# Perceiver layer on eight cores: from the queries on, a core computes its own 64 tokens with all columns

## The chip, the cores and the metric

The kernel runs on the eight NeuronCores of one Trainium2 chip, all with the same program and each with its own inputs. A core has five engines with queues of their own: TensorE (PE; PEld is its weight load), VectorE (DVE), ScalarE (ACT), GpSimd (POOL) and SyncE (SP), which here issues the weight loads. The engines wait for one another through semaphores. The metric is the time of the slowest core in microseconds; lower is better.

## What is computed

Four batch items of 128 tokens with 2048 features pass through one layer of three parts. Only the frame matters here:

```python
x: (4, 128, 2048)
# 1. attention and MLP with small weights ("a", "m"): x -> residual
# 2. grouped-query attention, int4 weights of 2048 x 4096 (q), 2048 x 1024 (k, v), 4096 x 2048 (o)
w = (qw.astype(float32) - 8) * repeat(scales, 128, axis=0)
q, k = rope(norm(x) @ w_q), rope(norm(x) @ w_k);  v = norm(x) @ w_v
x = x + softmax(causal(q k^T / sqrt(128))) v @ w_o      # 32 heads, 8 key/value heads
# 3. routed low-rank layer
h = norm(x);  p = softmax(h @ router_w.T);  the two best of 16 experts, weights wt
x = x + h @ base_w.T + base_b + 0.5 * sum_e wt[e] * (h @ A.T) @ B[e].T
```

The 2048 x 2048 base weight and the 1024 x 2048 stack of the sixteen B are the float weights of the last part.

## The kernel before

Two cores share one batch item. Both do parts 1 and 2 in full, for all 128 tokens; in part 3 each computes half of the 2048 output columns (`OWN = D // HALVES = 1024`), again for all 128 tokens. There is no exchange between cores.

**Weights.** All large weights come through a ring of 24 buffers (`RING`), each a group of two tiles of 128 x 512 values of four bytes (512 KB), issued by SyncE in order (`Weights.load`, L199). A group goes into a buffer when the tiles of the group 24 before it are used, so loads run up to 24 groups ahead and across the parts. The streams are "a", "m", "g" (the int4 codes, 320 tiles) and "f" (part 3, 48 tiles: 32 of the base weight, 16 of the experts').

**Float tiles (a, m, f).** A float product is made of rounded parts: ScalarE copies a tile to its high part `WH` (L221), VectorE or GpSimd subtracts to get the low part `WL` (L230, `by_pool` says which: in "f" GpSimd has tiles 0 to 2, each third one, and each second one within `ROUTING`), and TensorE does three matmuls, x-high by WH, x-high by WL, x-low by WH (`product`, L245 to L247). There are eight WH and eight WL (`PART_SLOTS`); a high part waits until TensorE has used the tile eight before it.

**Attention (g).** Twenty sets of 16 tiles: v, v, k, k, eight q, eight o (`SETS`). The code tiles are the stationary operand, read as fp8, and the tokens' high and low parts in f16 are the moving one (`XH`, `XL`; for o the context's `CH`, `CL`): two matmuls of 128 columns for each of the four 128-blocks of a tile (L1704, L1705). The products carry their scales on 128 input rows, so they can't add up in PSUM: each goes to 128 columns of a bank and is scaled from there. The work goes in pairs of tiles, 160 in all. Of a pair, two blocks of each tile go to a "vector bank", where VectorE scales and adds them into `acc` or `acc_o`, 128x128 at a time (L1427, four a pair); the other two go to a "scalar bank", where ScalarE scales them to a buffer `z` (L1602, four a pair; every eighth pair VectorE does it in one step, L1439), and GpSimd adds `z` to the accumulator, 128x512 (L1378). There are seven `z` (`ZB`) and three banks of either kind (`NB`). The accumulator of a set starts from the zero-point term (`zero`), has four columns of blocks for sums and two spare ones, and GpSimd's `merge` (L1383) puts these together. Each of GpSimd's adds waits for the one before it into the same place. In the first pairs of o nothing is added (`FIRST`), the last two are left to TensorE's turn of the output (`LAST`, L1800).

After a q set VectorE makes the rotary products `QC`, `QS` (L1489, L1490), and the softmax of a head group follows in pieces hooked between later pairs: scores (L1743 to L1747), row maximum (L1504), exponent, normalisation (L1512), turn, values, the context's parts (L1517). An engine meets its hooks in the fixed order of `run`.

**Part 3 (f).** Norm (L280, L287), turn of x, its parts `XH`, `XL` (L1902), router products beside the first eight tiles, 20 small routing steps on VectorE from tile 15 on, two per tile (`ROUTE_AT`, `PER_TILE`), the expert rows `ET` turned and split (L1965), then the expert tiles. `own` gathers residual, bias and, at the end, the two PSUM banks (L1983), and is stored in two pieces.

Of the kernel before, what the change touches and what calls it, by code (L numbers as in the profile page):

```python
# [25 lines left out]
OWN = D // HALVES  # L26
# [4 lines left out]
ROUTING = (16, 28)  # L31
# [47 lines left out]
F_BLOCKS = OWN // NT  # L79
# [168 lines left out]


class Norm:  # L250


    def __init__(self, s, arena, R, rows, stats, taken=False):

        self.R, self.rows, self.stats, self.taken = R, rows, stats, taken
# [9 lines left out]
    def pool(self, eng):  # L265

        eng.memset(self.nhalf[:, :], -0.5).then_inc(self.rstd_steps, 1)
        eng.wait_ge(self.var_done, 1)
        eng.tensor_scalar(self.veps[:, :], self.mv[:, 1:2], EPS, None, ALU.add).then_inc(self.rstd_steps, 1)
        eng.wait_ge(self.rstd_steps, 2)  # L270
        eng.tensor_tensor(self.rstd[:, :], self.veps[:, :], self.nhalf[:, :], ALU.pow).then_inc(self.rstd_steps, 1)

    def moments(self, eng, loaded=None):
# [6 lines left out]
        eng.bn_aggr(self.mv[:, :], self.stats[:, :, :].rearrange("p c s -> p (c s)")).then_inc(self.var_done, 1)  # L280

    def scale(self, eng):
        eng.wait_ge(self.var_done, 1)
        eng.wait_ge(self.rstd_steps, 3)
        for c in range(4):
            cols = slice(c * NT, (c + 1) * NT)
            eng.tensor_scalar(self.rows[:, cols], self.R[:, cols], self.mv[:, 0:1], self.rstd[:, 0:1],  # L287
                              ALU.subtract, ALU.mult).then_inc(self.scaled, 1)


def turn_chunk(eng, dst, src, ident, c, done):

    for k in range(4):
        mm = eng.transpose(dst[:, k * P:(k + 1) * P], src[:, (4 * c + k) * P:(4 * c + k + 1) * P], ident[:, :])
# [9 lines left out]
def blocks4(ap):  # L304
    return ap.rearrange("p (c t) -> p c t", c=4)

# [790 lines left out]
def grouped_query_attention(nc, env, t):  # L1097
# [11 lines left out]
    V_TOP = 16384.0  # L1109
    R, ident, st = env["R"], env["ident"], env["weights"]  # L1110
# [9 lines left out]
    with ExitStack() as ctx:  # L1120
# [11 lines left out]
        CS = ar.sb("CS", [P, P])  # L1132
# [5 lines left out]
        acc_o = ar.sb("acc_o", [P, 16, P])  # L1138
# [4 lines left out]
        QC = [ar.sb(f"QC{n}", [P, REP, P]) for n in range(3)]  # L1143
        QS = [ar.sb(f"QS{n}", [P, REP, P]) for n in range(3)]
# [6 lines left out]
        E = ar.sb("E", [P, REP, P])  # L1151
        PT = ar.sb("PT", [P, REP, P])
        CH = [ar.sb(f"CH{n}", [P, REP, P], F16) for n in range(CB)]
        CL = [low.sb(f"CL{n}", [P, REP, P], F16) for n in range(CB)]
        nmax = ar.sb("nmax", [P, 2, REP])
        rsum = ar.sb("rsum", [P, REP])
        rinv = ar.sb("rinv", [P, REP])
# [18 lines left out]
        y_dve = s.sem("y_for_vector")  # L1176
        summed = s.sem("summed")
# [39 lines left out]
        VECTOR_BANKS, SCALAR_BANKS = banks[0:NB], banks[NB:2 * NB]  # L1217

        score_bank, value_bank = banks[2 * NB:]

        x_banks = [banks[n] for n in (0, 5, 6, 7)]
        PAIRS = G_TILES // 2
        SET_PAIRS = KD // 2
        turn_of_pair, turn_of_zero, turns = {}, {}, []
        for n in range(len(SETS)):
            if n in zero_order:
                turn_of_zero[n] = len(turns)
                turns.append(("zero", n))
            for p in range(SET_PAIRS * n, SET_PAIRS * (n + 1)):
                turn_of_pair[p] = len(turns)  # L1230
                turns.append(("pair", p))

        def vector_bank(p):
            return VECTOR_BANKS[p % NB]

        def scalar_bank(turn):
            return SCALAR_BANKS[turn % NB]
# [12 lines left out]
        def by_vector(p):  # L1250
            return p % SET_PAIRS in Z_VECTOR and p not in FIRST
# [6 lines left out]
        def free_scalar_bank(pe, turn):  # L1258

            if turn >= NB:  # L1260
                kind, n = turns[turn - NB]
                if kind == "zero":
                    pe.wait_ge(zero_copied, zero_order[n] + 1)
                else:
                    wait_z(pe, n)
# [66 lines left out]
        bc = lambda ap: ap.unsqueeze(1).broadcast_to([ap.shape[0], REP, P])  # L1332
# [3 lines left out]
        def _(sp):  # L1336
            for dst, src in ((flat(rt[:, :, :]), t["g_rope"]), (mask[:, :], t["causal"]),
# [875 lines left out]
```

## Time and profile before

| | us |
|---|---|
| timed runs, median (range) | 515.65 (515.0 to 515.98) |
| profiled execution, span of the slowest core | 516.4 |
| spans of the eight cores | 505.9 to 516.4 |
| busy PE, PEld | 415.7, 363.5 |
| busy DVE, POOL, ACT | 422.7, 311.8, 302.5 |
| parts 1 and 2 up to the first query pair | about 242 |
| query and output sets | about 207 |
| part 3, from its first norm step | 60.6 |

Busy time is a sum over stages with different limits, so it is read stage by stage. The page's slices show VectorE at 9 tenths or more through most of the second half, and the DMA engines too, until the last layer, in which nothing is loaded. Busy TensorE in this profile includes matmuls in the pipeline, so the distance between the starts of two matmuls tells more than their duration.

### The profile page before, as it was taken

What the parts mean: (1) busy time and instruction counts of PE and PEld (TensorE: products, weight loads), DVE (VectorE), ACT (ScalarE), POOL (GpSimd) and SP (SyncE); (2) the same over time, 40 slices, a digit from 0 to 9 for tenths busy, and PEclk for the clock granted to TensorE, in tenths of its full rate; (3) what the DMA queues carried; (4) which work ended last, traced back from release to release, by engine and by line L of the source; (5) the groups of instructions that cost most, each with busy time, mean ns of one, the idle gap of its engine ahead of it and who ended that gap; (6) DMA issues with size and microseconds to landing.
All of it is one profiled execution on the core that took longest, in us unless ns stands there. A gap on an engine that the chain in (4) does not pass through costs nothing. (4 is left out here: it accounts for less than half of the span.)

```text
span 516.4 us, 11314 instructions; the slowest of 8 cores (505.9 to 516.4 us)
## 1 busy us (share of the span) xinstructions
PE 415.7 (81%) x3969; PEld 363.5 (70%) x3969; DVE 422.7 (82%) x999; ACT 302.5 (59%) x896; POOL 311.8 (60%) x260
## 2 busy tenths in 40 slices
PE   2859891777899258997989989788989999759786
PEld 2838681755688258887978878777887887648574
DVE  2877639457855986789999999999999999876996
ACT  0445651447656114766666677677787886454761
POOL 0353006564432515887877887877797899743752
PEclk9969897789887667887668799999999999978989
DMA  7999920157864048999979999989999999990001
GB/s 178 341 343 309 325 87 0 23 154 232 278 218 159 0 106 283 284 342 339 302 269 305 331 316 308 326 284 304 328 321 337 341 312 329 349 329 37 1 0 43
DMA packets 37725, 122.26 MB, mean 237 GB/s; under 512 B 7442, under 2 KB 7954, under 8 KB 37412
## 3 DMA queue, kind: packets, MB, share of 16 engines
q1 hardware_dynamic: 34434, 120.45, 71.7%
q10 hardware_dynamic: 3234, 1.09, 1.0%
q8 instruction: 32, 0.52, 0.5%
q14 instruction: 25, 0.20, 0.2%
HBM read 120.99 MB, written 0.52 MB: 235 GB/s over the span
## 5 line engine op out<-in xcount | busy, mean ns | idle before, releaser
L1704 PE MATMUL g_bank<-g_low_XH,ring 128*128 128x128 f16 x768 | 107.5, 239 | 13.7 <-DVE g_low_acc L1427 12.9
L230 POOL TENSOR_TENSOR WL<-ring,WH 128x512 fp32r<-128x512 f32 x54 | 75.1, 1404 | 68.4 <-ACT WH L221 68.3
L1427 DVE SCALAR_TENSOR_TENSOR g_low_acc<-g_bank,g_low_ST,g_low_acc 128x128 f32<-128x128 f32 x380 | 102.2, 339 | 9.4 <-PE g_bank L1705 7.7
L1705 PE MATMUL g_bank<-g_low_XL,ring 128*128 128x128 f16 x768 | 107.6, 240 | 0.0
L1704 PEld LDWEIGHTS g_bank<-g_low_XH,ring 128*128 128x128 fp8e4 x768 | 82.7, 108 | 19.7 <-issue 16.2
L1705 PEld LDWEIGHTS g_bank<-g_low_XL,ring 128*128 128x128 fp8e4 x768 | 83.4, 109 | 1.5 <-issue 1.3
L221 ACT ACTIVATE WH<-ring 128x512 fp32r<-128x512 f32 x116 | 68.1, 626 | 24.9 <-PE f_bank L247 14.1
L230 DVE TENSOR_TENSOR WL<-ring,WH 128x512 fp32r<-128x512 f32 x62 | 58.2, 968 | 26.4 <-ACT WH L221 26.1
L1378 POOL TENSOR_TENSOR g_low_acc<-g_low_acc,g_z 128x512 f32<-128x512 f32 (+1 forms) x54 | 67.8, 1255 | 13.9 <-ACT g_z L1602 7.0
L1704 PE MATMUL g_bank<-g_CH,ring 128*128 128x128 f16 x512 | 62.1, 219 | 6.4 <-DVE g_low_acc L1427 2.0
L1427 DVE SCALAR_TENSOR_TENSOR g_acc_o<-g_bank,g_low_STO,g_acc_o 128x128 f32<-128x128 f32 x248 | 66.3, 342 | 0.1
L1705 PE MATMUL g_bank<-g_low_CL,ring 128*128 128x128 f16 x512 | 61.9, 219 | 0.6 <-issue 0.6
L1602 ACT ACTIVATE g_z<-g_bank,g_low_ST 128x128 f32<-128x128 f32 x176 | 50.1, 402 | 16.5 <-PE g_bank L1705 16.3
L1378 POOL TENSOR_TENSOR g_low_acc<-g_low_acc,g_low_z 128x512 f32<-128x512 f32 (+1 forms) x40 | 51.7, 1293 | 12.9 <-ACT g_low_z L1602 6.9
L1704 PEld LDWEIGHTS g_bank<-g_CH,ring 128*128 128x128 fp8e4 x512 | 49.6, 98 | 13.9 <-issue 10.2
L1705 PEld LDWEIGHTS g_bank<-g_low_CL,ring 128*128 128x128 fp8e4 x512 | 50.0, 98 | 2.3 <-issue 2.1
L1378 POOL TENSOR_TENSOR g_acc_o<-g_acc_o,g_z 128x512 f32<-128x512 f32 x34 | 44.3, 1309 | 8.0 <-ACT g_z L1602 3.2
L1602 ACT ACTIVATE g_low_z<-g_bank,g_low_ST 128x128 f32<-128x128 f32 x132 | 37.6, 396 | 16.5 <-PE g_bank L1705 16.4
L1602 ACT ACTIVATE g_z<-g_bank,g_low_STO 128x128 f32<-128x128 f32 x128 | 35.9, 418 | 10.4 <-PE g_bank L1705 10.4
L1378 POOL TENSOR_TENSOR g_acc_o<-g_acc_o,g_low_z 128x512 f32<-128x512 f32 x26 | 33.8, 1305 | 4.2 <-ACT g_low_z L1602 1.7
L1602 ACT ACTIVATE g_low_z<-g_bank,g_low_STO 128x128 f32<-128x128 f32 x92 | 26.1, 415 | 6.8 <-PE g_bank L1705 6.8
L301 PE MATMUL a_bank<-identity 128*128 128x128 f32 x168 | 23.7, 297 | 5.7 <-DMA identity<-in_ident 5.7
(345 smaller groups left out, 908.9 us busy)
## 6 DMA issues: line engine op xcount, KB each, us to landing
ring<-in_g_stream SPq DMA_DIRECT2D x160, 512.0 KB, 7.5
ring<-in_m_stream SPq DMA_DIRECT2D x26, 512.0 KB, 19.2
ring<-in_f_stream SPq DMA_DIRECT2D x24, 512.0 KB, 18.6
ring<-in_a_stream SPq DMA_DIRECT2D x8, 512.0 KB, 15.4
residual<-in_x SPq DMA_DIRECT2D x4, 256.0 KB, 5.3
early<-in_a_read SPq DMA_DIRECT2D x1, 1024.0 KB, 12.3
early<-in_m_read SPq DMA_DIRECT2D x1, 1024.0 KB, 6.0
early<-in_g_scale_rows SPq DMA_DIRECT2D x1, 768.0 KB, 6.5
```

What stands on the lines that cost most here:

```text
L221: eng.activation(self.WH[n % PART_SLOTS][:, :], self.tile(name, t), ACT.Copy).then_inc(self.hi_done, 1)
L230: eng.tensor_tensor(self.WL[n % PART_SLOTS][:, :], self.tile(name, t), f32(self.WH[n % PART_SLOTS][:, :]), ALU.subtract).then_inc(self.lo_ ...
L301: eng.matmul(bank[:, 0:P], ident[:, :], ident[:, :], start=True, stop=True)
L1378: pool.tensor_tensor(dst, dst, src, ALU.add).then_inc(z_added, 1)
L1427: dve.scalar_tensor_tensor(out=dst, in0=src, scalar=scale, in1=dst, op0=ALU.mult, op1=ALU.add)\
L1602: last = act.activation(dst, bank[:, (2 * e + j) * P:(2 * e + j + 1) * P], ACT.Copy, scale=scale)
L1704: pe.matmul(y, codes[:, c], high, start=True, stop=False)
L1705: mm = pe.matmul(y, codes[:, c], low, start=False, stop=True)
```

## The change

From the q sets on, a core handles only its own 64 tokens (`OWN = P // HALVES = 64`), and in part 3 all 2048 columns. The host orders the tokens of an item so that the core's own 64 stand first, with mask and rotary tables in the same order; keys and values are still made for all 128.

- q and o pairs: the moving operand has 64 columns, so all eight blocks of a pair fill one bank of 512. VectorE scales the whole bank in one step (`whole_pair`), and GpSimd adds all of `z` (128x512), for each pair. ScalarE has no part in them. v and k pairs are as before, but all six banks now rotate in one order (`bank_of`, `free_bank`).
- Rotary products, softmax, context and output of a head group have half the tokens; two heads share 128 rows of the scores.
- Part 3: x's high parts (64 tokens) and low parts (64 tokens) stand beside each other as one stationary operand `XHL`, and a tile takes two matmuls (`joint_product`): the sum for the high rows and the one for the low rows lie in the two halves of a bank's partitions and are added at the end (`copy_low`, `finish`). There are 96 tiles, 4 blocks of 16 and 4 of 8; `ROUTING` is (22, 42), and the routing has 21 steps, one per tile. The bias is added in four pieces into the residual.

The core of the diff:

```diff
-OWN = D // HALVES
+OWN = P // HALVES
-ROUTING = (16, 28)
+ROUTING = (22, 42)
-F_BLOCKS = OWN // NT
+F_BLOCKS = D // NT
+    def joint_product(self, eng, name, t, xhl, bank, first, last):
+        wh, wl = self.wait_parts(eng, name, t)
+        eng.matmul(bank[:, :], xhl, wh[:, :], start=first, stop=False)
+        eng.matmul(bank[:, :], xhl, wl[:, :], start=False, stop=last).then_inc(self.used, 1)
...
+            def whole_pair(n, k0, p):
...
+                dve.wait_ge(st.codes_used, 2 * p + 2)
+                if p >= ZB:
+                    dve.wait_ge(z_added, added_after[p - ZB])
...
+                dve.tensor_tensor(by_block(dst), by_block(bank_of("whole", p)[:, :]),
+                                  scales.unsqueeze(2).broadcast_to([P, 8, OWN]), ALU.mult).then_inc(z_done_dve, 1)
...
+                if n in order and p >= KV_PAIRS:
+                    if k == 0:
+                        pool.wait_ge(zero_copied, zero_order[n] + 1)
+                    else:
+                        pool.wait_ge(z_added, added_after[p - 1])
+                    dst = flat(acc[order[n] % 2][:, 0:4, :])
...
+            def finish(n):
+                st.wait_used(dve, "f", BASE + (n + 1) * KE - 1)
+                dve.tensor_tensor(R[mine, columns(n)], R[mine, columns(n)], banks[4 + n][mine, :], ALU.add).then_inc(high_added, 1)
+                dve.wait_ge(high_added, n + 1)
+                dve.wait_ge(low_copied, n + 1)
+                dve.tensor_tensor(R[mine, columns(n)], R[mine, columns(n)], lows[n % 2][:, :], ALU.add).then_inc(out_added, 1)
```

VectorE in the second query set, before (L1427 are the scale-and-add steps, L1439 the scaling of a scalar bank, L1489 and L1490 the rotary products, L1504 and L1506 the row maximum):

```order
L1427 SCALAR_TENSOR_TENSOR g_low_acc_1797<-g_bank,g_low_ST,g_low_acc_1797 128x128 x12
L1439 TENSOR_TENSOR g_z_1803<-g_bank,g_low_ST 128x512
L1427 SCALAR_TENSOR_TENSOR g_low_acc_1797<-g_bank,g_low_ST,g_low_acc_1797 128x128 x4
L1489 TENSOR_TENSOR g_QC_1810<-g_low_acc_1798,g_rope 128x512
L1490 TENSOR_TENSOR g_QS_1813<-g_low_acc_1798,g_rope 128x512
L1427 SCALAR_TENSOR_TENSOR g_low_acc_1797<-g_bank,g_low_ST,g_low_acc_1797 128x128 x4
```

and after, at the same place:

```order
L1445 TENSOR_TENSOR g_low_z_1803<-g_bank,g_low_ST 128x512
L1445 TENSOR_TENSOR g_low_z_1804<-g_bank,g_low_ST 128x512
L1445 TENSOR_TENSOR g_z_1805<-g_bank,g_low_ST 128x512
L1445 TENSOR_TENSOR g_z_1806<-g_bank,g_low_ST 128x512
L1523 TENSOR_TENSOR g_QC_1812<-g_low_acc_1800,g_rope 128x256
L1524 TENSOR_TENSOR g_QS_1815<-g_low_acc_1800,g_rope 128x256
```

Each pair has one VectorE step in place of four or five, and the rotary products have half the size.

GpSimd over the end of one set and the start of the next query set, before (L1383 is the merge):

```order
L1378 TENSOR_TENSOR g_low_acc_1797<-g_low_acc_1797,g_z_1804 128x512
L1383 TENSOR_TENSOR g_low_acc_1797<-g_low_acc_1797 128x256
L1378 TENSOR_TENSOR g_low_acc_1798<-g_low_acc_1798,g_z_1805 128x256
L1378 TENSOR_TENSOR g_low_acc_1798<-g_low_acc_1798,g_z_1806 128x512
L1378 TENSOR_TENSOR g_low_acc_1798<-g_low_acc_1798,g_low_z_1800 128x512
```

and after:

```order
L1400 TENSOR_TENSOR g_low_acc_1799<-g_low_acc_1799,g_z_1806 128x512
L1406 TENSOR_TENSOR g_low_acc_1799<-g_low_acc_1799 128x256
L1400 TENSOR_TENSOR g_low_acc_1800<-g_low_acc_1800,g_z_1807 128x512
L1400 TENSOR_TENSOR g_low_acc_1800<-g_low_acc_1800,g_z_1808 128x512
L1400 TENSOR_TENSOR g_low_acc_1800<-g_low_acc_1800,g_low_z_1802 128x512
```

The number of adds is the same; the first of a query set is now as large as the others.

VectorE in the routing of part 3, before (L230 is a low part, the others are routing steps):

```order
L230 TENSOR_TENSOR WL_64<-ring,WH_56 128x512
L1921 TENSOR_SCALAR f_one_8887<-f_key,f_small 128x16
L1936 SCALAR_TENSOR_TENSOR f_probs<-f_one_8887,f_probs 128x16
L1917 TENSOR_REDUCE f_small<-f_probs 128x1
L1918 SCALAR_TENSOR_TENSOR f_key<-f_probs,f_small,f_iota 128x16
L230 TENSOR_TENSOR WL_58<-ring,WH_50 128x512
```

and after:

```order
L230 TENSOR_TENSOR WL_62<-ring,WH_54 128x512
L1981 SCALAR_TENSOR_TENSOR f_probs<-f_one_7232,f_probs 64x16
L1961 TENSOR_REDUCE f_small<-f_probs 64x1
L230 TENSOR_TENSOR WL_64<-ring,WH_56 128x512
L1962 SCALAR_TENSOR_TENSOR f_key<-f_probs,f_small,f_iota 64x16
L1964 TENSOR_REDUCE f_small<-f_key 64x1
```

Two routing steps stand between two low parts of VectorE, not four.

## Rows read from the trace of the kernel before

**Rows 1.** The slowest core: its span and mean granted clock.
```profile
core 0: 516.4 us, clock 0.872
```

**Rows 2.** Stretches: us, busy PE, PEld, DVE, ACT, POOL; clock, DMA share, GB/s.
```profile
248.20:358.20 110.00, 96.15 (x1195) 87.53 (x1193) 106.23 (x304) 75.48 (x277) 89.36 (x74) 0.88 0.94 302
358.20:449.00 90.80, 81.27 (x1146) 70.69 (x1144) 88.68 (x298) 69.52 (x263) 78.57 (x61) 1.00 1.00 330
...
455.80:465.80 10.00, 7.39 (x34) 6.24 (x35) 8.87 (x11) 7.58 (x13) 6.27 (x7) 0.67 0.94 317
465.80:477.30 11.50, 11.50 (x59) 9.94 (x58) 7.07 (x11) 5.69 (x9) 3.89 (x3) 0.86 0.05 18
477.30:491.70 14.40, 10.26 (x42) 7.30 (x40) 13.09 (x26) 9.14 (x17) 9.32 (x7) 1.00 0.00 1
```

**Rows 3.** Groups by form, 241 to 452 us: busy us, mean ns, idle before.
```profile
L1427 DVE SCALAR_TENSOR_TENSOR g_low_acc<-g_bank,g_low_ST,g_low_acc 128x128 f32<-128x128 f32 x265 | 71.5, 338 | 2.3 <-PE g_bank L1705 2.2
...
L1439 DVE TENSOR_TENSOR g_low_z<-g_bank,g_low_ST 128x512 f32<-128x512 f32 x4 | 2.7, 680 | 0.0
```

**Rows 4.** Timeline of GpSimd: start, us, instructions.
```profile
198.79 2.69 POOL L1378 TENSOR_TENSOR g_low_acc<-g_low_acc,g_low_z 128x512 f32<-128x512 f32 x2 [1.69 <-ACT g_low_z L1602]
...
248.16 0.73 POOL L1383 TENSOR_TENSOR g_low_acc<-g_low_acc 128x256 f32<-128x256 f32 x1
...
355.18 2.94 POOL L1378 TENSOR_TENSOR g_low_acc<-g_low_acc,g_z 128x512 f32<-128x512 f32 x2
358.19 0.73 POOL L1383 TENSOR_TENSOR g_low_acc<-g_low_acc 128x256 f32<-128x256 f32 x1
360.32 1.28 POOL L1378 TENSOR_TENSOR g_acc_o<-g_acc_o,g_z 128x512 f32<-128x512 f32 x1 [1.40 <-ACT g_z L1602]
...
428.62 5.33 POOL L1378 TENSOR_TENSOR g_acc_o<-g_acc_o,g_z 128x512 f32<-128x512 f32 x4
...
447.71 1.27 POOL L1378 TENSOR_TENSOR g_acc_o<-g_acc_o,g_z 128x512 f32<-128x512 f32 x1
```

**Rows 5.** Timeline of TensorE.
```profile
342.71 0.23 PE L1704 MATMUL g_bank<-g_low_XH,ring 128*128 128x128 f16 x1 [0.72 <-ACT g_low_z L1602]
...
343.11 0.22 PE L1705 MATMUL g_bank<-g_low_XL,ring 128*128 128x128 f16 x1
...
465.63 0.63 PE L246 MATMUL f_bank<-WL,f_XH 128*128 128x512 f32 x1
466.06 0.63 PE L247 MATMUL f_bank<-WH,f_XL 128*128 128x512 f32 x1
```

**Rows 6.** The stretch of the query and output pairs; the loads of the ring.
```profile
241.80:443.50 201.70, 179.20 (x2362) 160.16 (x2362) 197.50 (x607) 146.91 (x543) 167.73 (x134) 0.92 0.97 315
...
414.77 34.76 SPq L199 DMA_DIRECT2D ring<-in_f_stream  x24
```

**Rows 7.** Timeline of VectorE in the last layer.
```profile
455.84 0.26 DVE L280 BATCH_NORM_AGGREGATE f_ln_mv<-row_stats 128x2 f32<-128x24 f32 x1 [1.03 <-PEq L142]
...
463.39 2.47 DVE L1902 TENSOR_TENSOR f_XL<-f_bank,f_XH 128x512 fp32r<-128x512 f32 x4
465.78 3.56 DVE L230 TENSOR_TENSOR WL<-ring,WH 128x512 fp32r<-128x512 f32 x4
...
482.24 1.66 DVE L230 TENSOR_TENSOR WL<-ring,WH 128x512 fp32r<-128x512 f32 x1
...
486.70 0.69 DVE L230 TENSOR_TENSOR WL<-ring,WH 128x512 fp32r<-128x512 f32 x1
...
500.95 9.29 DVE L230 TENSOR_TENSOR WL<-ring,WH 128x512 fp32r<-128x512 f32 x8
...
512.69 0.69 DVE L1983 TENSOR_TENSOR f_own<-f_own,f_bank 128x512 f32<-128x512 f32 x1 [1.85 <-PE f_bank L247]
```

**Rows 8.** Timelines of GpSimd and of ScalarE in the last layer.
```profile
494.82 2.28 POOL L230 TENSOR_TENSOR WL<-ring,WH 128x512 fp32r<-128x512 f32 x1 [4.37 <-ACT WH L221]
...
478.33 5.93 ACT L221 ACTIVATE WH<-ring 128x512 fp32r<-128x512 f32 x10
```

More of the change, by code:

```diff
@@ L1223, in grouped_query_attention, with bank_of @@
         SET_PAIRS = KD // 2
-        turn_of_pair, turn_of_zero, turns = {}, {}, []
+        KV_PAIRS = SET_PAIRS * sum(1 for m, _ in SETS if m in "vk")
+        turn_of, turns = {}, []
         for n in range(len(SETS)):
             if n in zero_order:
-                turn_of_zero[n] = len(turns)
                 turns.append(("zero", n))
             for p in range(SET_PAIRS * n, SET_PAIRS * (n + 1)):
[L1230 to L1237, printed above, removed]
+                turns += [("vector", p), ("scalar", p)] if p < KV_PAIRS else [("whole", p)]
+        for at, x in enumerate(turns):
+            turn_of[x] = at
+        def bank_of(kind, n):
+            return banks[turn_of[kind, n] % UNITS]
         def sums_until(tile):
@@ L1694, in pair @@
                         if n in order:
-                            if n == 0 and half == 0 and k % 4 == 0:
-                                pe.wait_ge(x_low, k // 4 + 1)
-                            high, low = XH[:, k, :], XL[:, k, :]
+                            high, low = XH[:, k, 0:OWN], XL[:, k, 0:OWN]
                         else:
@@ L1700, in pair @@
                             high, low = CH[i % CB][:, o_tile(k)[0], :], CL[i % CB][:, o_tile(k)[0], :]
+                        codes = st.codes(2 * p + e)
+                        for j in range(4):
+                            c, y = slice(j * P, (j + 1) * P), bank[:, (4 * e + j) * OWN:(4 * e + j + 1) * OWN]
+                            pe.matmul(y, codes[:, c], high, start=True, stop=False)
+                            mm = pe.matmul(y, codes[:, c], low, start=False, stop=True)
+                    mm.then_inc(st.codes_used, 2)
+                    return
+                for half in range(2):
+                    kind = ("vector", "scalar")[half]
+                    bank = bank_of(kind, p)
+                    free_bank(pe, kind, p)
+                    for e in range(2):
+                        k = k0 + e
+                        if n == 0 and half == 0 and k % 4 == 0:
+                            pe.wait_ge(x_low, k // 4 + 1)
+                        high, low = XH[:, k, :], XL[:, k, :]
                         codes = st.codes(2 * p + e)
@@ L1795, in turn_output @@
                         parts = [acc_o[:, 4 * n + j, :]]
-                        if half and j >= 2:
+                        if half:
                             wait_z(pe, PAIRS - 1)
-                            parts += [z[p % ZB][:, n % 2, j - 2, :] for p in LAST]
+                            at = (4 * (n % 2) + j) * OWN
+                            parts += [z[p % ZB][:, :, :, :].rearrange("p a b n -> p (a b n)")[:, at:at + OWN] for p in LAST]
                         for at, part in enumerate(parts):
-                            mm = pe.matmul(out_bank(n)[:, j * P:(j + 1) * P], part, ident[:, :], start=at == 0,
+                            mm = pe.matmul(out_bank(n)[own, j * P:(j + 1) * P], part, ident[:, :], start=at == 0,
                                            stop=at == len(parts) - 1)
@@ L1927, in _ @@
             routing = [
-                lambda: dve.tensor_copy(res[:, :], banks[6][:, 0:AR]),
-                lambda: dve.tensor_tensor(res[:, :], res[:, :], banks[6][:, AR:2 * AR], ALU.add),
+                lambda: dve.tensor_copy(parts[:, :], banks[0][other, 0:2 * AR]),
+                lambda: dve.tensor_tensor(parts[:, :], parts[:, :], banks[0][mine, 0:2 * AR], ALU.add),
+                lambda: dve.tensor_tensor(res[:, :], parts[:, 0:AR], parts[:, AR:2 * AR], ALU.add),
                 lambda: dve.tensor_reduce(nmax, logits, AXX, ALU.max, negate=True),
@@ L2182, in _layouts, with _by_half @@
+def _by_half(common, half):
+    order = _order(half)
+    causal = np.where(np.tril(np.ones((P, P))) > 0, 0.0, -3e38).astype(np.float32)[order][:, order]
+    return {"causal": causal, "g_causal": np.tile(causal[:OWN], (P // OWN, 1)),
+            "g_rope": common["g_rope"][:, :, order].reshape(P, -1)}
 def _layouts(i):
-    common = {**_xattn_layout(i), **_gqa_layout(i)}
+    common = {**_xattn_layout(i), **_gqa_layout(i), **_ffn_layout(i)}
     router = np.concatenate([np.asarray(i["L0_ffn_A"]), np.asarray(i["L0_ffn_router_w"])], 0).T
```

354 lines of the change are left out of this document (187 added, 167 removed).

## The prediction

> **What bounds the kernel now.** I read the cores first: core 0 has the longest span, 516.4 us, and is the one followed here [rows 1]. The timed median is 515.65; I make the sum against the 516.4 of the profiled execution and take 0.7 off at the end.
>
> Then the busy times by stretch [rows 2]. The change starts at the queries. Ahead of it nothing changes but the rotation of six PSUM banks in the v and k sets, so the trace up to 248.2 us stands. Behind it there are three stretches: the query sets (110.0 us), the output sets (90.8 us), and the last layer from 455.8 us on.
>
> In the query sets VectorE is busy 106.2 of 110.0 us and GpSimd 89.4. In the output sets VectorE has 88.7 of 90.8 and GpSimd 78.6. VectorE is first in line, but GpSimd stands close behind, and the change doesn't touch the number of its adds. The groups by form [rows 3] show the load: per pair of tiles four VectorE scale-and-add steps of 0.34 us, and on GpSimd one 128x512 add of 1.28 us [rows 4], plus a merge per set.
>
> GpSimd's own pace has to be read from starts, not durations. Each query add waits for the one before it into the same accumulator. Two undisturbed ones take 2.69 us from 198.79 on, the second's duration is 1.27, so they start 1.42 apart. In the output sets one add in four is free of that wait: four take 5.33 from 428.62 on, 1.35 from start to start [rows 4].
>
> TensorE is no bound there: at the full clock its matmuls start 56 ns apart (342.71 to 343.11 holds seven steps), 0.9 us for the 16 of a pair [rows 5]. Weights stream at 0.97 of the DMA engines' time and 315 GB/s between the first query pair and the last output pair [rows 6].
>
> In the last layer every 128x512 weight tile is split by ScalarE (high part) and by VectorE or GpSimd (low part). While VectorE is full, eight low parts take 9.29 us, and with GpSimd's share they are 12 tiles: 1.16 us per VectorE low part, 0.77 us a tile [rows 7]. One low part alone is 0.68 us; it reads 1.7 when a GpSimd one is under way, and GpSimd's, 1.3 alone, reads up to 2.28 when VectorE has an instruction with two SBUF inputs running [rows 7, 8]. The two engines exclude each other there. VectorE operations with a PSUM input stay at 0.68 (L1439) [rows 3]. No weight stream stands behind this stage now: DMA is at 0.05 and less after 465.8 us [rows 2], since the ring of 24 holds the whole stream.
>
> **The change part by part.** Queries and outputs, 128 pairs:
> - VectorE: four steps of 0.34 become one 128x512 scaling with a PSUM input, 0.68 [rows 3]. Eight pairs are 5.4 us a set, with rope, softmax and context steps some 9 to 10. VectorE is no longer the bound. ScalarE loses its four scalings a pair.
> - TensorE: still 16 matmuls a pair, now of 64 columns. At the full clock I take at most the 56 ns of now. No row has this size with these weights; half the columns would give 28. Either is under GpSimd's pace.
> - GpSimd: the first pair of a query set is now a full 128x512 add too. A set is seven steps of 1.42, 1.35 from the last add to the merge, 0.7 for the merge (two adds from 355.18, the merge at 358.19 [rows 4]): 12.0 us, eight sets 95.9. Rope (two operations) and the normalisation have two SBUF inputs and stand in the way of an add, now at half the size; I give each 0.2 us, 4.5 in all, so 100.4. The last merge ahead of the queries starts at 248.16 and the last of the queries at 358.19, 110.0 us. Gain 9.6.
> - Outputs: 60 adds (two pairs write first, two are left to TensorE) by 1.37, between the two paces, are 82.2, with the last duration and 2 us for such collisions 85.2, against 360.32 to 448.98, 88.7 [rows 4]. Gain 3.5. The turn of the output gets eight more matmuls of 128 columns, against stationary blocks of half the columns: nothing.
>
> So the first half of the change gives 13.1 us. What is late next is GpSimd's chain. Its bounds: without any collision 19.6 us; with GpSimd as often kept waiting as now, 6.
>
> The weight stream: 315 GB/s at a share of 0.97 [rows 6] means 1.62 us for the 512 KB of a pair at full use. The ring holds 24 pairs; I take 20 of them as loaded when the queries begin. The other 108 of the 128 need 175 us, and the chain takes 186. It stays covered.
>
> The last layer: 96 tiles, not 48, for the same 128 columns of stationary operand (64 tokens' high parts beside 64 tokens' low parts).
> - Head, 455.84 to the first VectorE low part at 465.78, 9.9 us: the four low parts of x have half the elements, 2.47 becomes some 1.5. 8.9.
> - Tiles 0 to 14: eight low parts on VectorE by 1.16, 9.3.
> - Tiles 15 to 41, with the routing: 15 low parts by 1.16, 17.4, and 21 small steps. The 20 steps of now lie in a stretch in which VectorE is busy 13.1 us, of which four low parts take 3.7 [rows 2, 7]: 9.4. With the waits for GpSimd and one more step 10.5. Together 27.9.
> - Tiles 42 to 95: 36 low parts by 1.16, 41.8. VectorE also gets four bias additions (two SBUF inputs, 1.16 each, 4.6), two low parts of the expert rows (0.4 each), and twice a pair of additions that finish a block (0.68 and 1.16). Together 50.9.
> - Tail: the last product (two matmuls, 0.43), ScalarE's copy beside the first addition, the second addition: 1.9.
>
> Sum 98.9, against 57.5 from 455.84 to 513.38 [rows 7]. Cost 41.4. TensorE's two matmuls a tile take half of 2 x 0.43 at the full clock (465.63 to 466.06 is one at the low clock [rows 5]), 0.43 us, and hide under this. ScalarE's high parts start 0.53 to 0.59 apart when nothing holds them (ten in 5.93) [rows 8], and are hidden too. Bounds: 36 if VectorE and GpSimd collide less than in that stretch; 48 if TensorE runs at the low clock for a part of it, where the two make 0.86 a tile.
>
> The stream of the last layer no longer fits the ring: 24 groups more. Its last group of now is issued by 449.5 (24 issues in 34.76 us from 414.77 [rows 6]) and has landed by about 466, where the DMA share falls from 0.94 to 0.05 [rows 2]. If the engines never rest, 24 more by 1.62 end at 505. The last low part is due at 540. Hidden. Only the iota and bias transfers, now queued behind a fuller stream, could be late for the routing step that waits for both; they have some 20 us.
>
> 516.4 - 13.1 + 41.4 = 544.7, less 0.7: **544 us**, slower by 5.5%.
>
> **A rule weighed against the rows.** First the row: at the full clock matmuls with a new 128x128 weight load each start 56 ns apart [rows 5], so a load of these weights takes no longer than that. The Trainium skill, TensorE: Matmul & The Clock Gate, section LDWEIGHTS, puts a load at its columns over 1.2 GHz, whatever moves through: an estimate of 107 ns for 128 columns. By that rule alone the 64-column matmuls would gain nothing, 128 pairs of 16 would take 218 us against 201.7 of now, and the sum would be 31 us higher than mine. The rows speak against it at the full clock.
>
> **The rivals.**
> A. TensorE becomes the bound. With half the columns it works less of the time, and the clock may fall: it stands at 0.67 in the ten us from 455.8, where TensorE is busy 7.4 of them [rows 2]. At the low level 512 columns take 0.43 us [rows 5], so 128 take 107 ns. If loads set this pace, 128 pairs of 16 take 219 us against 201.7 of now [rows 6], 17 us lost and not 13 gained, and 7 more in the last layer: 582 us. Against it: at 107 ns TensorE would be busy all the time, and at 64 columns the pace may be half of it. 0.10.
> B. The other side: VectorE and GpSimd collide little in the last layer, and ScalarE sets the pace. 96 tiles by 0.59 are 56.6, with head, copies and tail 72, 15 more than now. With the largest gain before it, 19.6, the time is 511. This decides below 0.6 us a tile; the rows show 0.77, and 0.68-us low parts reading 1.7. 0.06.
> C. The gain in the queries doesn't come: VectorE waits for the merge with its scalings queued behind it, and GpSimd starves. VectorE then has six pairs scaled ahead, 8 us of adds, so this needs waits of more than that. 557 us. 0.08.
>
> **How the numbers follow.** Forecast 0.74, A 0.10, B 0.06, C 0.08, and 0.02 for the rest. The forecast's own bounds are 516.4 - 19.6 + 36 - 0.7 = 532 and 516.4 - 6 + 48 - 0.7 = 558; C lies inside. Range 532 to 558. About 0.2% is what a measurement of this kernel can tell from no change. Faster is B and a little more, 0.07; same 0.01; slower 0.92.
>
> **What would show it.** After: GpSimd at over 0.9 busy in the query and output sets, merges 12 to 13 us apart, VectorE under 0.8 there; the last layer's first BN aggregate near 443 and its span some 100 us with VectorE at 0.97 or more. Query matmuls 107 ns apart would mean A, a last layer under 80 us B, merges still 13.8 apart C. I would be wrong if the additions of z on GpSimd ran faster than 1.3 us once VectorE is freed.

## The result, and the profile after

The kernel after takes **543.62 us** (median of four runs, 542.88 to 544.48), the kernel before, on the same chip, 515.82 (515.0 to 519.93). The ratio is 1.0526, with a 95% interval of 1.0471 to 1.0582: slower, by about as much as forecast (544). The total hides misses that cancel, so the stages are read one by one.

The profiled execution of after, to be read beside [rows 1]: core 0, which the prediction followed, core 7, the slowest, and the medians of the two dies.

```profile
core 0: 535.6 us, clock 0.822
core 7: 542.7 us, clock 0.785
die 0 (median of its cores): 537.4 us, clock 0.819
die 1 (median of its cores): 538.3 us, clock 0.804
```

The stretches of core 7, with the columns of [rows 2]: us, busy PE, PEld, DVE, ACT, POOL; clock, DMA share, GB/s. They are the queries, the outputs, the gap behind them, and the last layer. Core 7 is the one followed in this section.

```profile
251.00:350.40 99.40, 72.46 (x1262) 68.09 (x1263) 82.28 (x118) 12.58 (x39) 89.25 (x73) 0.71 0.99 324
350.40:433.00 82.60, 57.67 (x989) 47.41 (x987) 50.33 (x86) 5.35 (x20) 76.15 (x61) 0.73 1.01 327
433.00:447.00 14.00, 6.00 (x53) 5.76 (x51) 4.43 (x7) 0.00 (x0) 0.00 (x0) 0.87 0.99 339
447.00:540.00 93.00, 69.02 (x244) 45.15 (x244) 85.61 (x104) 60.03 (x109) 60.32 (x40) 0.85 0.61 194
```

VectorE falls from 0.97 of the query stretch to 0.83 and from 0.98 of the outputs to 0.61. GpSimd leads at 0.90 and 0.92. The third line is new in kind: 14 us in which GpSimd and ScalarE do nothing, VectorE 4.4 us, and only the DMA engines are full.

So that one core's luck doesn't enter, here are five points in time, each as the median over the eight cores, and the differences between neighbours: GpSimd's merge ahead of the first query set, its last query merge, its last add, the first BN aggregate of the last layer, and the end of VectorE.

| stretch | before | after | difference | forecast (core 0) |
|---|---|---|---|---|
| up to the first merge | 243.2 | 242.8 | -0.4 | 0 |
| queries | 106.7 | 99.4 | -7.3 | -9.6 |
| outputs, to the last add | 89.9 | 81.4 | -8.5 | -3.5 |
| last add to BN aggregate | 9.3 | 18.8 | +9.5 | 0 |
| last layer | 58.5 | 92.6 | +34.1 | +41.4 |
| sum | 507.6 | 535.0 | +27.4 | +28.3 |

**Queries and outputs.** GpSimd's timeline (start, us, instructions) in the last two query sets and the start of the outputs:

```profile
326.59 0.73 POOL L1406 TENSOR_TENSOR g_low_acc<-g_low_acc 128x256 f32<-128x256 f32 x1
327.27 5.49 POOL L1400 TENSOR_TENSOR g_low_acc<-g_low_acc,g_z 128x512 f32<-128x512 f32 x4
332.91 4.10 POOL L1400 TENSOR_TENSOR g_low_acc<-g_low_acc,g_low_z 128x512 f32<-128x512 f32 x3
337.15 1.27 POOL L1400 TENSOR_TENSOR g_low_acc<-g_low_acc,g_z 128x512 f32<-128x512 f32 x1
338.50 0.73 POOL L1406 TENSOR_TENSOR g_low_acc<-g_low_acc 128x256 f32<-128x256 f32 x1
...
351.10 1.26 POOL L1400 TENSOR_TENSOR g_acc_o<-g_acc_o,g_z 128x512 f32<-128x512 f32 x1
...
431.61 1.26 POOL L1400 TENSOR_TENSOR g_acc_o<-g_acc_o,g_z 128x512 f32<-128x512 f32 x1
```

No idle time stands before any of these query adds, and the merges are 11.9 us apart (326.59 to 338.50), six times running. The first query set takes 15.7 us and the second 12.2. In the first one GpSimd also has an addition for the keys, for which it waits and which is no part of the chain:

```profile
262.70 1.27 POOL L1411 TENSOR_TENSOR g_KT<-g_KT,g_turn 128x512 f32<-128x512 f32 x1 [1.33 <-DVE g_turn L1532]
```

The outputs take 81.8 us from the first add's start to the last one's end (351.10 to 432.87).

**The gap.** VectorE's timeline from the turn of the output into the last layer, idle time and its releaser in brackets:

```profile
432.30 0.68 DVE L1575 TENSOR_TENSOR residual<-residual,g_bank 64x512 f32<-64x512 f32 x1 [5.42 <-PE g_bank L1842]
...
439.64 1.27 DVE L1578 BATCH_NORM_STATS2 row_stats<-residual 64x6 f32<-64x512 f32 x2
447.20 0.26 DVE L286 BATCH_NORM_AGGREGATE f_ln_mv<-row_stats 64x2 f32<-64x24 f32 x1 [6.29 <-PEq L142]
448.53 1.91 DVE L293 TENSOR_SCALAR hidden<-residual,f_ln_mv,f_ln_rstd 64x512 f32<-64x512 f32 x4 [1.07 <-POOL f_ln_rstd L277]
450.36 1.48 DVE L1944 TENSOR_TENSOR f_AB<-early,f_AB 128x1280 fp32r<-128x1280 f32 x1
451.77 1.40 DVE L1948 TENSOR_TENSOR f_XHL<-f_bank,f_XHL 128x256 fp32r<-128x256 f32 x4
453.09 2.48 DVE L230 TENSOR_TENSOR WL<-ring,WH 128x512 fp32r<-128x512 f32 x4
```

VectorE has all statistics at 440.91 and starts the last layer at 447.20; before, the same wait was 1.03 us [rows 7]. The named releaser is the barrier between the stages, which says only that some engine came late. SyncE's queue in the same time shows which one:

```profile
379.28 28.78 SPq L199 DMA_DIRECT2D ring<-in_g_stream  x18
408.11 37.98 SPq L199 DMA_DIRECT2D ring<-in_f_stream  x24
447.15 0.58 SPq L1925 DMA_DIRECT2D f_iota<-in_iota  x1
```

SyncE issues the 24 groups of the last layer's weights until 446.09 and only then reaches the barrier. Before, that row ended at 449.53 on core 0 [rows 6], ahead of the statistics of that core (454.8). The issues are hardly slower by themselves (37.98 us in place of 34.76); what hid them now ends sooner. Core 7 is a mild case, since its last add comes late: the median over the eight cores of the wait between statistics and last layer is 10.2 us, against 1.03 before.

**The last layer.** The groups by form from 447 to 540 us (busy, mean ns, idle before):

```profile
L230 DVE TENSOR_TENSOR WL<-ring,WH 128x512 fp32r<-128x512 f32 x59 | 61.1, 1079 | 5.1 <-ACT WH L221 5.1
L230 POOL TENSOR_TENSOR WL<-ring,WH 128x512 fp32r<-128x512 f32 x37 | 59.4, 1619 | 27.8 <-ACT WH L221 27.8
L221 ACT ACTIVATE WH<-ring 128x512 fp32r<-128x512 f32 x96 | 55.3, 625 | 25.5 <-PE f_bank L253 25.0
L252 PE MATMUL f_bank<-WH,f_XHL 128*128 128x512 f32 x64 | 30.8, 481 | 15.8 <-DVE WL L230 10.4 <-POOL WL L230 5.3
```

TensorE waits for low parts, ScalarE waits for TensorE's release of the buffers, and the low parts wait for each other: a mean of 1.08 us on VectorE, where one alone takes 0.68 [rows 7]. From 491 us on, each low part of VectorE reads either 0.67 to 0.68 or 1.74 to 1.79, and nothing between. Its timeline late in the stage, where the bias additions show the same two sizes, and GpSimd's rows of the same time:

```profile
511.71 0.67 DVE L230 TENSOR_TENSOR WL<-ring,WH 128x512 fp32r<-128x512 f32 x1
512.31 1.76 DVE L1954 TENSOR_TENSOR residual<-residual,f_bias 64x512 f32<-64x512 f32 x1
514.00 0.67 DVE L230 TENSOR_TENSOR WL<-ring,WH 128x512 fp32r<-128x512 f32 x1
514.60 0.67 DVE L1954 TENSOR_TENSOR residual<-residual,f_bias 64x512 f32<-64x512 f32 x1
515.20 9.91 DVE L230 TENSOR_TENSOR WL<-ring,WH 128x512 fp32r<-128x512 f32 x9
```

```profile
512.05 1.47 POOL L230 TENSOR_TENSOR WL<-ring,WH 128x512 fp32r<-128x512 f32 x1 [2.08 <-ACT WH L221]
514.91 1.52 POOL L230 TENSOR_TENSOR WL<-ring,WH 128x512 fp32r<-128x512 f32 x1 [1.39 <-ACT WH L221]
```

GpSimd's low part of 512.05 is under way until 513.52 when VectorE's addition of 512.31 begins: that one takes 1.76 us and ends 0.55 us behind GpSimd. The addition of 514.60 began ahead of GpSimd's of 514.91 and takes 0.67; here GpSimd's is the longer one, 1.52 where its shortest takes 1.26. It is so throughout. On the eight cores, from 44 us behind the start of the layer on, all 106 long low parts of VectorE (over 1.6 us) began with a GpSimd one under way that had 0.3 us or more to go, and of the 179 short ones three did.

**TensorE's clock and its spacing.** The granted clock in the query stretch is 0.71, against 0.88 before, and TensorE is busy for 72.5 of 99.4 us, against 96.2 of 110.0 [rows 2]. Matmuls of 64 columns at the full level (the granted clock from 425.4 to 425.9 is 1.00), and at the low one (0.50 from 405.7 to 406.3):

```profile
425.61 0.19 PE L1729 MATMUL g_bank<-g_low_CL,ring 128*128 128x64 f16 x1
425.64 0.19 PE L1728 MATMUL g_bank<-g_CH,ring 128*128 128x64 f16 x1
425.67 0.19 PE L1729 MATMUL g_bank<-g_low_CL,ring 128*128 128x64 f16 x1
```

```profile
406.13 0.24 PE L1729 MATMUL g_bank<-g_low_CL,ring 128*128 128x64 f16 x1
406.19 0.24 PE L1728 MATMUL g_bank<-g_CH,ring 128*128 128x64 f16 x1
406.24 0.24 PE L1729 MATMUL g_bank<-g_low_CL,ring 128*128 128x64 f16 x1
```

They start 29 ns apart at 2.4 GHz (425.51 to 425.87 holds twelve steps, 30 ns) and 53 to 54 at 1.2 GHz. Sixteen make 0.5 or 0.9 us, both under GpSimd's 1.42. The clock did fall, as rival A said, but its price of 107 ns didn't come.

### The profile page after: what moved, and what is told of

The parts are those of the page before. It is cut to its first block and busy times, and to the rows that moved or that the text cites. A ratio compares the mean times of both kernels' runs of the same rounds, so it can differ in the third digit from the quotient of the medians.

```text
span 542.7 us, 10434 instructions; the slowest of 8 cores (534.2 to 542.7 us)
## 1 busy us (share of the span) xinstructions
PE 391.9 (72%) x3937; PEld 331.8 (61%) x3937; DVE 398.6 (73%) x640; ACT 200.4 (37%) x465; POOL 339.2 (63%) x277
## 5 line engine op out<-in xcount | busy, mean ns | idle before, releaser
L230 POOL TENSOR_TENSOR WL<-ring,WH 128x512 fp32r<-128x512 f32 x71 | 105.2, 1494 | 73.2 <-ACT WH L221 73.0
L230 DVE TENSOR_TENSOR WL<-ring,WH 128x512 fp32r<-128x512 f32 x93 | 93.7, 1043 | 24.9 <-ACT WH L221 24.7
L1728 PE MATMUL g_bank<-g_CH,ring 128*128 128x64 f16 x512 | 44.4, 213 | 11.5 <-DMA ring<-in_g_stream 6.8
L1728 PE MATMUL g_bank<-g_low_XH,ring 128*128 128x64 f16 x512 | 45.1, 215 | 10.3 <-DVE g_z L1445 5.3
L1729 PE MATMUL g_bank<-g_low_XL,ring 128*128 128x64 f16 x512 | 45.0, 215 | 0.0
L1729 PE MATMUL g_bank<-g_low_CL,ring 128*128 128x64 f16 x512 | 44.3, 213 | 0.0
L1729 PEld LDWEIGHTS g_bank<-g_low_XL,ring 128*128 128x128 fp8e4 x512 | 42.0, 113 | 1.0 <-issue 0.3
L252 PE MATMUL f_bank<-WH,f_XHL 128*128 128x512 f32 x64 | 30.8, 481 | 15.8 <-DVE WL L230 10.4
L1465 DVE SCALAR_TENSOR_TENSOR g_low_acc<-g_bank,g_low_ST,g_low_acc 128x128 f32<-128x128 f32 x124 | 33.3, 342 | 7.1 <-PE g_bank L1745 7.1
L1744 PE MATMUL g_bank<-g_low_XH,ring 128*128 128x128 f16 x256 | 35.8, 243 | 3.7 <-DVE g_low_acc L1465 3.7
L1745 PE MATMUL g_bank<-g_low_XL,ring 128*128 128x128 f16 x256 | 35.8, 243 | 0.0
```

What stands on the lines that cost most here:

```text
L230: eng.tensor_tensor(self.WL[n % PART_SLOTS][:, :], self.tile(name, t), f32(self.WH[n % PART_SLOTS][:, :]), ALU.subtract).then_inc(self.lo_ ...
L252: eng.matmul(bank[:, :], xhl, wh[:, :], start=first, stop=False)
L1465: dve.scalar_tensor_tensor(out=dst, in0=src, scalar=scale, in1=dst, op0=ALU.mult, op1=ALU.add)\
L1728: pe.matmul(y, codes[:, c], high, start=True, stop=False)
L1729: mm = pe.matmul(y, codes[:, c], low, start=False, stop=True)
L1744: pe.matmul(y, codes[:, c], high, start=True, stop=False)
```

## The experiments

All runs stand beside runs of the kernel before on the same chip. The medians of the kernel before lie between 515.44 and 517.15 us in the groups of runs, so a difference between two groups is uncertain by some 2 us. Diffs are against the kernel after where nothing else is said.

**e1: the attention of the change with the last layer of before.** The stage of part 3, its constants and its helpers are the old ones; attention keeps 64 tokens. The second 64 tokens' output isn't computed.

```diff
-OWN = P // HALVES
+OWN = D // HALVES
-ROUTING = (22, 42)
+ROUTING = (16, 28)
-F_BLOCKS = D // NT
+F_BLOCKS = OWN // NT
...
+    OWN = P // HALVES
```

> The half of the change in the query and output sets alone, with the last layer of before (128 tokens, 1024 columns, 48 tiles). Left out: the attention of the second 64 tokens of a core, so those rows reach the last layer unfinished; its work is that of before. My theory: GpSimd's chain of adds paces both kinds of sets (11.9 us a query set), which takes 18 us off up to the last add, and the end of the stage gives some 8 of them back, since SyncE is still issuing loads: about 507 us, faster by 9. Rival: the gain up to the last add arrives in full, 498 us.

Measured: 507.69 us, ratio 0.9851 (0.9809 to 0.9893), 7.8 us under the 515.44 of before. By medians of the cores the queries take 99.2 us and the outputs 81.3, as in the whole change, and the last add to the aggregate 17.4.

**e2: the last layer of the change with the attention of before.**

```diff
-        QC = [ar.sb(f"QC{n}", [P, REP, OWN]) for n in range(3)]
+        QC = [ar.sb(f"QC{n}", [P, REP, P]) for n in range(3)]
...
-            def whole_pair(n, k0, p):
...
-                if p >= KV_PAIRS:
-                    whole_pair(n, k0, p)
-                    return
```

> The attention of before (all 128 tokens, own 64 first) with the last layer of the change (64 tokens, 96 tiles). My theory: the last layer costs 35 to 41 us more whatever stands before it: 551 to 557 us, and the two halves add up to the whole change (e1 and this one, with their signs, give 28). Rival: the last layer is slow only because the weight stream is behind after the faster attention; then it costs less here, under 545 us.

Measured: 550.77 us, ratio 1.0694 (1.0649 to 1.0738), 35.3 us over before. The last layer takes 92.3 us. The halves add up: -7.8 + 35.3 = 27.5, and the whole change costs 27.8, so they don't act on each other by more than these numbers can tell. The attention half gives back 8 of its 16 us of gain before the last layer has begun (17.4 us from the last add to the aggregate in e1, 9.3 before).

**e3: all low parts of the last layer on VectorE, tiles 0 to 2 apart.**

```diff
-        if name == "f" and ROUTING[0] <= t < ROUTING[1]:
-            return t % 2 == 0
+        if name == "f":
+            return t < POOL_FIRST[name]
```

> The changed kernel, with every low part of the last layer from tile 3 on given to VectorE; GpSimd keeps tiles 0 to 2. My theory: the two engines exclude each other, so a low part on GpSimd costs 1.25 us of both and one on VectorE 0.61; the layer is then 93 x 0.61 and some 12 us of small steps, 16 to 18 us less: about 526 us. Rival: VectorE is simply full, and more tiles on it make it later: 93 x 1.04 (its mean now) in place of 62, over 555 us.

Measured: 529.21 us, ratio 1.0284 (1.0235 to 1.0332), 14.4 less than after, a little short of the 16 to 18 expected. The last layer takes 79.9 us, 12.7 less. VectorE does 93 low parts in less busy time than its 59 in after; its group by form, and a row of its timeline:

```profile
L230 DVE TENSOR_TENSOR WL<-ring,WH 128x512 fp32r<-128x512 f32 x93 | 58.7, 679 | 5.0 <-ACT WH L221 4.9
```

```profile
479.04 15.13 DVE L230 TENSOR_TENSOR WL<-ring,WH 128x512 fp32r<-128x512 f32 x25
```

25 in 15.13 is 0.61 a tile. So GpSimd's help made the stage slower.

**e10: the other way, every second low part on GpSimd.**

```diff
-        if name == "f" and ROUTING[0] <= t < ROUTING[1]:
+        if name == "f" and t >= 3:
             return t % 2 == 0
```

> The changed kernel with every second low part of the last layer on GpSimd, in all of it and not only in the routing. If VectorE and GpSimd exclude each other in these steps, GpSimd's longer turn (about 1.25 us against 0.6) costs more the more tiles it has: two tiles take 1.85, 0.93 us a tile against 0.77 to 0.87 now, so the last layer is 6 to 12 us longer and the time 549 to 555. If the two only work side by side and the split of a third is what leaves VectorE the bound, an even split makes it shorter: VectorE has 48 in place of 59 low parts, some 11 by 1.2 fewer, the time 530 to 536.

Measured: 552.44 us, ratio 1.069 (1.0633 to 1.0747). The last layer is 97.0 us, 4.4 more than after, which is less than the 6 to 12 expected; the rest of the 9 us lies ahead of it, where nothing was changed. Both engines' low parts are longer (450 to 540 us):

```profile
L230 POOL TENSOR_TENSOR WL<-ring,WH 128x512 fp32r<-128x512 f32 x49 | 81.5, 1693 | 9.4 <-ACT WH L221 9.1
L230 DVE TENSOR_TENSOR WL<-ring,WH 128x512 fp32r<-128x512 f32 x44 | 60.0, 1403 | 6.3 <-ACT WH L221 6.3
```

VectorE's mean goes 679, 1079, 1403 ns as GpSimd has none, a third and half of the low parts. With e3, and with the rows of both engines above, this shows mutual exclusion and not a shortage of VectorE. By the Trainium skill, SBUF — State Buffer, section Who interferes with whom, a VectorE instruction with two SBUF inputs contends with a GpSimd instruction that reads SBUF, and the pair of ports is an exclusive lock. The trace agrees: VectorE's instruction takes 0.67 or 1.76 us, by whether GpSimd's is already under way.

**e4: fewer weight groups issued ahead of the barrier.** In the attention stage SyncE issues only 12 of the 24 groups of the last layer, the others in the stage itself.

```diff
-    def load(self, eng, name):
+    def load(self, eng, name, ahead=RING):
...
-        until = min(end + RING, len(self.freed))
+        until = min(end + ahead, len(self.freed))
...
-            st.load(sp, "g")
+            st.load(sp, "g", 12)
```

> The changed kernel, with only 12 groups of the last layer's stream issued within the attention stage and the others at the head of the last layer. My theory: the last layer starts 6 us late (VectorE done at 440.9, first step at 447.2) because SyncE is held at its issues by the full DMA queue, and the stages end together; with 12 fewer issues there it is free in time: about 537.5 us, and the last layer's first step 6 us earlier. Rival: the wait is for something else, or the later issues cost what is won: 543 to 545 us.

Measured: 534.86 us, ratio 1.0378 (1.0335 to 1.0421), 8.8 less than after. SyncE and VectorE on core 7:

```profile
404.02 18.76 SPq L199 DMA_DIRECT2D ring<-in_f_stream  x12
436.35 0.59 SPq L1925 DMA_DIRECT2D f_iota<-in_iota  x1
```

```profile
434.10 1.27 DVE L1578 BATCH_NORM_STATS2 row_stats<-residual 64x6 f32<-64x512 f32 x2
436.40 0.26 DVE L286 BATCH_NORM_AGGREGATE f_ln_mv<-row_stats 64x2 f32<-64x24 f32 x1 [1.02 <-PEq L142]
```

The wait at the barrier is 1.02 us again, on this core and in the median of the eight, and from the last add to the aggregate it is 10.1 us in the median, against 18.8. SyncE, busy with its issues, was the late engine. The issues that were put off cost nothing that shows: the last layer takes 92.8 us, against 92.6.

**e5: what sets the pace of queries and outputs?** GpSimd's add is left out for every second of their pairs, so the sums of those pairs are missing from the result.

```diff
+        SKIPPED = [p for p in range(KV_PAIRS, PAIRS) if p % 2 and p not in LAST]
...
-            count += p not in FIRST and p not in LAST
+            count += p not in FIRST and p not in LAST and p not in SKIPPED
...
-                if p in FIRST or p in LAST:
+                if p in FIRST or p in LAST or p in SKIPPED:
```

> The changed kernel; left out: GpSimd's add of every second query and output pair (the scaled blocks of those pairs are not summed). My theory of the attention half: GpSimd's chain is the pace, and the weight stream, at 1.6 us a pair of tiles at full use, stands just behind it. Then the query sets get shorter (the ring's 20 loaded pairs are used up, the last merge 10 us or more earlier), the output sets run at the stream's pace, and the last pair comes at most 5 us earlier than now; the time is 538 to 543 us. Rival: the chain alone sets the time; half of its 120 adds of 1.4 us fall away, and the time drops by 40 us or more, to about 500 us.

Measured: 543.35 us, ratio 1.0502 (1.0465 to 1.054), the time of after. The queries shrink from 99.4 to 73.8 us, so GpSimd's chain does set their pace. But TensorE's last output matmul starts at 419.5 in the median, against 420.9: all but 1.4 us of what was won is lost again before it. TensorE's waits from 245 to 425 us on core 2 (us in total, times, longest), and the stretches:

```profile
PE g_bank L1729 <- DMA ring<-in_g_stream: 34.5, 46, 2.3
```

```profile
245.00:316.00 71.00, 55.99 (x1086) 51.93 (x1084) 59.30 (x102) 10.93 (x33) 45.90 (x39) 0.84 0.99 323
316.00:425.00 109.00, 78.19 (x1170) 62.19 (x1169) 57.50 (x100) 6.66 (x26) 38.74 (x31) 0.67 0.99 324
```

The weights come at 323 and 324 GB/s in both stretches, as in after (324 and 327), though the engines do less. In after the same wait is already there, 6.8 us in the outputs:

```profile
PE g_bank L1728 <- DMA ring<-in_g_stream: 6.8, 9, 1.9
```

So the weight stream is next, right behind the chain. In this kernel faster adds alone would gain next to nothing.

**e6: e3 and e4 together.**

> The changed kernel with both e3 and e4. My theory: the exclusion of VectorE and GpSimd in the last layer (14 us) and SyncE's wait at the stage's end (9 us) are separate costs and add up: 520 us, which is still slower than before. Rival: with the last layer faster, the late loads bind and the sum doesn't arrive: 526 us or more.

Measured: 522.47 us, ratio 1.0099 (1.0069 to 1.013). The gains of 14.4 and 8.8 make 23.2, and 21.2 came; the difference is no more than groups of runs differ by.

**e7: the kernel before with the low parts of its last layer on VectorE**, the edit of e3.

> The kernel before, with the low parts of the last layer from tile 3 on given to VectorE. My theory: the exclusion costs there too, in the routing stretch and the tail, but TensorE's 0.70 us a tile is the floor: the last layer of 57.5 us becomes some 51, the time about 510 us. Rival: TensorE covers it already; 515 us.

Measured: 511.12 us, ratio 0.9882 (0.9828 to 0.9936). The last layer goes from 58.5 to 52.0 us.

**e8: the kernel before with both edits.**

> The kernel before with e3's low parts and e4's 12 groups. SyncE's issues were not late there (the first step of the last layer stood at 455.8, VectorE's last step of the stage at 454.8), so my theory gives no more than 1 us over e7: about 509 us. Rival: the same wait is hidden there as well, and it gains as much as e4 did, 9 us: 501 us.

Measured: 512.94 us, ratio 0.9903 (0.9868 to 0.9938), no better than e7. Before, nothing waits for SyncE at that barrier, so there is nothing to win there; my expectation of 509 was too low.

**e9: the kernel before with the low parts of all three float streams on VectorE**, the first tiles of each apart.

```diff
-        if name == "f" and ROUTING[0] <= t < ROUTING[1]:
-            return t % 2 == 0
-        return t < POOL_FIRST[name] or t % 3 == 2
+        return t < POOL_FIRST[name]
```

> The kernel before with VectorE making the low parts of all three float streams, the first tiles of each apart. If the low parts of the last layer alone gave the gain of e7 and the middle stage (the MLP) is not held by VectorE, the time is that of e7, 508 to 512 us. If VectorE with 0.68 us a low part is the bound of the MLP too (its other work there on top), the stage gets longer and the time is over 514. If VectorE and GpSimd hinder each other in the MLP as in the last layer, it is under 507.

Measured: **506.9 us**, ratio 0.9799 (0.9743 to 0.9855), the fastest kernel of this study, and ahead of both that it began with. Its last layer is that of e7 (52.0 us); the first matmul of the attention stage starts at 186.9 in the median, not 191.5. Up to 190 us VectorE's low parts have a mean of 687 ns (52 of them), where the kernel before has 966 (34 of them). So the two engines hinder each other in parts 1 and 2 as well.

**e11: the kernel after with the edits of e4 and e9.**

> The changed kernel with both mends (at most 12 weight groups of the last layer issued in the attention stage, low parts on VectorE) and, in the first two streams too, the low parts on VectorE, the first tiles apart. If the gain of e9 over e7 lies in those two streams (the first query-stage matmul 4.5 us earlier in the median of the cores), it comes here too and the time is that of e6 less 4 to 5 us, 517 to 519: even with every mend the changed kernel stays behind the kernel before with one. If e9 gained by chance or by something else, it is 522.

Measured: 518.84 us, ratio 1.0025 (0.9986 to 1.0064): the time of before, and 12 us behind e9. (The stage that the expectation names by the queries is the attention stage; its first matmul is at 186.6.) Between these two, each with its mends, the change is seen clean: the aggregate of the last layer comes at 429.8 and not 445.7, 15.9 us sooner, and the last layer takes 80.3 and not 52.0 us, 28.3 more.

## Why the prediction came out

By its own steps:

- **What bounds the kernel: held.** VectorE gives up first place in the queries to GpSimd, at the pace read from starts: 11.9 us a set, where the prediction had 12.0 and 4.5 us of collisions on top in all. 99.4 us came for 100.4, in part by luck: the last six sets have no such collision (six by 11.9), and the first two take 4.1 us more than that pace, mostly in the first, where the addition for the keys (L1411) and the wait for it stand, which the sum had not. Core 0 of before, on which it leaned, was long in this stretch (110.0, the median core 106.7), so the gain of 9.6 is 7.3 by medians. Rival C (merges still 13.8 apart) is out.
- **The output sets: the term was undersized.** 3.5 us of gain were forecast, 85.2 us from the first add to the end of the last; it is 81.8. The pace was right: the 59 steps from the first of the 60 adds to the last take 80.5 us (351.10 to 431.61), 1.36 each, for 1.37. But the sum has 60 steps and the last add's duration, one step too many, and the 2 us for collisions didn't come. With 88.7 before that is 6.9 like for like, and 8.5 by the medians.
- **"The turn of the output: nothing" and the barrier behind it: wrong.** This is the step that failed. 9.5 us were lost there. By the medians the turn with its additions and statistics, from the end of the last add on, grew only from 6.6 to 7.4 us; the wait at the barrier behind it grew from 1.03 to 10.2, and that is SyncE's issues. The prediction looked at when those groups land, and found them hidden; it didn't ask what stands behind the issues in SyncE's queue, though two of its own numbers were at odds: issues through at 449.5 and the first step of the last layer near 443. e4 takes 8.7 of the 9.5 away.
- **"It stays covered" held by less than it said.** It took 175 us of stream against 186 of chain. The chain took 182 (251.00 to 432.87), the DMA engines were at 0.99 and 1.01, and TensorE waited 6.8 us for weights. e5 shows that the margin is gone. The two misses belong together: in the full stream each issue of SyncE is held, 24 in 37.98 us.
- **The last layer: right mechanism, oversized, 92.3 for 98.9** on core 7. The head is 5.9 us, forecast 8.9: the four norm steps take 1.91 and not 4.87 us. Tiles 0 to 14 are 11.0 (9.3), 15 to 41 are 27.3 (27.9), 42 to 95 are 45.3 (50.9), since a VectorE low part costs 1.03 there and not 1.16, (45.3 less 8.3 for the other steps) / 36. The tail is 2.8 (1.9). Rival B is out: 0.6 us a tile, its point of decision, comes only when GpSimd keeps off (e3), and even then the layer takes 80 and not 72 us.
- **Rival A: its clock came, its price didn't.** The clock fell to 0.71, but matmuls of half the columns start twice as often at either level: 29 and 53 ns, where 128 columns have 56 and, by the estimate, 107. The rule of the Trainium skill that was weighed (TensorE: Matmul & The Clock Gate, LDWEIGHTS, 107 ns a load) doesn't hold for these 8-bit weights of 128 columns. The Trainium skill, on the same page, section Weight-path perf modes — Fast Weight Load (FWL) and DoubleRow, has loads of 128 columns of 8-bit weights four times as fast in theory, and about twice as fast in a measurement. From the 107 ns that makes estimates of 27 and 53 ns a load. The trace, with 29 ns from start to start at 2.4 GHz, agrees with the first and not with the second.

That the sum was good to 1 us is luck: misses offset one another. By the table above, 7.3 us too much for the last layer and 5.0 too little gain in the outputs stand against 9.5 of loss that weren't seen and 2.3 too much gain in the queries. Of the signs that were to show it, VectorE under 0.8 in the queries (0.83) and 0.97 or more in the last layer (0.92) were not met, and the merges, 11.9 us apart in six of the eight sets, lie just under the 12 to 13 named.

The head of the last layer was explained by no experiment. Its rows, before and after, suggest, no more, that the order in which the two engines begin decides who waits. Before, on core 0 (VectorE, then GpSimd):

```profile
457.19 4.87 DVE L287 TENSOR_SCALAR hidden<-residual,f_ln_mv,f_ln_rstd 128x512 f32<-128x512 f32 x4 [1.09 <-POOL f_ln_rstd L271]
```

```profile
457.69 4.09 POOL L230 TENSOR_TENSOR WL<-ring,WH 128x512 fp32r<-128x512 f32 x3 [0.61 <-ACT WH L221]
```

After, GpSimd's low parts are the long ones, 11.80 for five, of which the first two take 7.6:

```profile
449.05 11.80 POOL L230 TENSOR_TENSOR WL<-ring,WH 128x512 fp32r<-128x512 f32 x5 [0.63 <-ACT WH L221]
```

TensorE then waits 2.80 us for one of them. The head won 3.0 us on the forecast and tiles 0 to 14 gave back 1.7; that this wait is the reason isn't shown:

```profile
456.75 0.80 PE L252 MATMUL f_bank<-WH,f_XHL 128*128 128x512 f32 x1 [2.80 <-POOL WL L230]
```

## What to carry to other kernels

Splitting by tokens in place of columns halves the work that goes with tokens and doubles what goes with weights; where each weight tile has a cost of its own (here a high and a low part, 0.6 us at best), that is the number to put first. Follow each queue that the shortened path runs beside to its next barrier, by when it has finished issuing and not by when its transfers land: SyncE's held issues cost 9 us that no engine's busy time shows. And before a second engine is given a share of two-input SBUF work, measure the first alone: here taking GpSimd out of it made the kernel before 2% faster.

## What the runs showed that was not expected

- VectorE's low parts last 0.67 or some 1.76 us late in the last layer and nothing between, and VectorE alone does them all sooner (0.61 us a tile, e3) than with GpSimd's help (0.77 in [rows 7]; 0.69 in after, where 36 low parts of 1.03 us go with 54 tiles, and everything else VectorE does there is held up too).
- Matmuls of 64 columns with a fresh load of 128x128 8-bit weights each start 29 ns apart at 2.4 GHz and 53 at 1.2.
- With eight cores loading, a core gets 323 to 327 GB/s over the 180 us of queries and outputs, and this did not change when the engines' pace did (e5).
- An issue of a 512 KB group is itself long where the stream is full: in after, from 425 to 446 us, each takes SyncE 1.05 to 2.5 us though TensorE has freed all buffers by 426.2; from 457 us on, in the last layer, they take 0.33 to 0.63. e4 shows what this costs; what holds the issue was not tested.
